# A two-layer graph network on one core: block normalisation of the first layer by groups of ten, inside the block loop

## The chip, the cores and the metric

The kernel runs on 1 core of a Trainium2 chip. The metric is the device time of one launch in microseconds; the number of the kernel before is the median of 3 runs. The profile comes from one further execution of the same program.

## The reference, cut to what matters

There are 6250 nodes with 256 features and 106250 directed edges. The first layer is a message network with a residual update, the second takes a mean over neighbours. A layer norm stands behind each.

```python
# layer 0: messages, summed by node, then the update of each node
msg = silu(concat(x[src], x[dst], d2) @ mW1 + mb1)
msg = silu(layer_norm(msg, ln_g, ln_b) @ mW2 + mb2)
agg = segment_sum(msg, src, 6250)
y = silu(concat(x, agg) @ uW1 + ub1) @ uW2 + ub2
x1 = layernorm(x + (x + y))            # (v - mean) / sqrt(var + eps), per row
# layer 1: mean over neighbours
agg = segment_sum(x1[src], dst, 6250) / max(count, 1)
out = layernorm(x1 + relu(agg @ W.T + b))
```

The change is about the line that makes `x1`.

## The kernel before, in words

The program writes out one instruction stream per engine; semaphores order them, and each engine takes its own stream in order. It has these stages: tables of places and weights, a message loop over 208 groups of four edge tiles (`message_loop`, up to about 2876 us), the block update of layer 0 (to about 3088 us), the gathers and sums of layer 1 (to about 4137 us), and a tail that finishes layer 1 block by block.

The nodes are cut into 50 blocks of 125 rows. In the block update step `q` does, on each engine:

- SP (`load_0`): four loads of 128 KB, one from each table of sums, into one of two buffers; it waits until the sum of block `q - 2` has read the buffer.
- POOL (`copy_x`, L594): copies the block's x for PE to transpose.
- DVE (`block_0`): `add_tables(q)` adds the four tables (L1502, L1507); `hidden(q - 2)` adds the first bias (L1451); `result(q - 5)` adds the second bias (L1458), makes the new row `2x + y` (L1463) and its statistics (L1473).
- PE: transposes of x and agg (L801), the first product (L809), transposes of the hidden row (L818), the second product (L827), for blocks `q`, `q - 1`, `q - 3` and `q - 4`.
- ACT: evictions of the transposes (L1017, L1030) and the Silu (L1024).

The helper `steps` writes out the first and the last steps and puts the middle in a hardware loop, four steps a turn on DVE, ACT and PE. All 50 rows stay on chip in the tile `rows`. When the last statistics are there, `block_scales` makes mean and inverse root for all fifty blocks at once (seven operations and twelve of `inverse_root`, 50 columns wide), `normalise` runs fifty times on DVE (L1495), and SP stores five groups of ten blocks to `x1_tab` (`store`, L471), each group by one DMA of 1120 KB and one of 130 KB, waiting for ten normalised rows before each. POOL then waits for all the stores:

```python
            pool.wait_ge(s_x1st, STORES)
            ...
            for tile in range(TILE_QUADS * QT):
```

Behind that wait POOL issues 832 indirect gathers from `x1_tab` (L604), four tiles to a step of layer 1. DVE clears `rows` behind the same wait (`clear_rows`, L1528). PE sums the gathered rows by node (L855), DVE adds the sums in (L1549). The tail of layer 1 already normalises by groups: `group_scales` after each ten rows on DVE, rows on ACT with a scale and a shift (L1056), the last five on DVE (L1495), and stores to `out`.

Of the kernel before, what the change touches and what calls it, by code (L numbers as in the profile page):

```python
# [14 lines left out]
N = 6250  # L15
D = 256
# [3 lines left out]
LN_EPS = 1e-5  # L20
# [6 lines left out]
NB = 125  # L27
BLOCKS = N // NB
# [24 lines left out]
def gnn(nc, x, src, dst, edge_w, mW1, mb1, ln_g, ln_b, mW2, mb2, uW1, ub1, uW2, ub2, W, b, out):  # L53
# [13 lines left out]
    with ExitStack() as ctx:  # L67
# [3 lines left out]
        def sem(name):  # L71
            return ctx.enter_context(nc.semaphore(name))
# [200 lines left out]
        k = [{n: sem(f"b{l}_{n}") for n in BLOCK} for l in range(2)]  # L273
        s_mean, s_biased, s_shift = sem("s_mean"), sem("s_biased"), sem("s_shift")
# [25 lines left out]
        assert QT * TILE_QUADS >= TILES + 1 and QT * TAIL_QUADS + 2 >= BLOCKS  # L300

# [66 lines left out]
        def _(sp):  # L368
# [98 lines left out]
            steps(sp, BLOCKS, 0, load_0)  # L467
# [4 lines left out]
            for g in range(BLOCKS // GROUP):  # L472
                sp.wait_ge(k[0]["norm"], GROUP * (g + 1))
                store(g, x1_tab[0:N, :], s_x1st)
# [434 lines left out]
        def _(ac):  # L909
# [123 lines left out]
            steps(ac, BLOCKS, 3, block_0, by=4)  # L1033
# [35 lines left out]
        def _(dve):  # L1069
# [384 lines left out]
            def result(q, par, l):  # L1454
                row = rows[0:NB, bass.ds(q, 1), 0:D].rearrange("p a d -> p (a d)")
                if l == 0:
# [4 lines left out]

                    dve.wait_ge(t["xcopy"], q + 1)
# [12 lines left out]
            def block_scales():  # L1475
                dve.wait_ge(t["stat"], BLOCKS)

                nc.vector.tensor_tensor(momb[:, 0], bstb[:, :, 1], bstb[:, :, 4], ALU.subtract).then_inc(t["mom"], 1)
                nc.vector.tensor_tensor(momb[:, 1], bstb[:, :, 1], bstb[:, :, 4], ALU.add).then_inc(t["mom"], 1)
                nc.vector.tensor_tensor(momb[:, 2], bstb[:, :, 2], bstb[:, :, 5], ALU.add).then_inc(t["mom"], 1)  # L1480
                dve.wait_ge(t["mom"], 3)
                nc.vector.scalar_tensor_tensor(out=momb[:, 0], in0=momb[:, 0], scalar=0.25, in1=momb[:, 0],
                                               op0=ALU.mult, op1=ALU.mult).then_inc(t["mom"], 1)
                nc.vector.tensor_scalar(momb[:, 1], momb[:, 1], 0.5, None, ALU.mult).then_inc(t["mom"], 1)
                nc.vector.tensor_scalar(momb[:, 2], momb[:, 2], 1.0 / D, LN_EPS, ALU.mult, ALU.add)\
                    .then_inc(t["mom"], 1)
                dve.wait_ge(t["mom"], 6)
                nc.vector.tensor_tensor(momb[:, 2], momb[:, 2], momb[:, 0], ALU.add).then_inc(t["mom"], 1)
                dve.wait_ge(t["mom"], 7)
                inverse_root(dve, momb[:, 2], [nwb[:, i] for i in range(4)], t["newt"], 0)  # L1490
                dve.wait_ge(t["newt"], NEWTON_OPS)
# [18 lines left out]
            def block_0(q, par):  # L1510
# [60 lines left out]
            def group_scales(g):  # L1571
                own = slice(g * GROUP, (g + 1) * GROUP)
                m, n = 7 * g, g * NEWTON_OPS
                dve.wait_ge(t["stat"], (g + 1) * GROUP)
                nc.vector.tensor_tensor(momb[:, 0, own], bstb[:, own, 1], bstb[:, own, 4], ALU.subtract)\
                    .then_inc(t["mom"], 1)
                nc.vector.tensor_tensor(momb[:, 1, own], bstb[:, own, 1], bstb[:, own, 4], ALU.add)\
                    .then_inc(t["mom"], 1)
                nc.vector.tensor_tensor(momb[:, 2, own], bstb[:, own, 2], bstb[:, own, 5], ALU.add)\
                    .then_inc(t["mom"], 1)  # L1580
                dve.wait_ge(t["mom"], m + 3)
                nc.vector.scalar_tensor_tensor(out=momb[:, 0, own], in0=momb[:, 0, own], scalar=0.25,
                                               in1=momb[:, 0, own], op0=ALU.mult, op1=ALU.mult).then_inc(t["mom"], 1)
                nc.vector.tensor_scalar(momb[:, 1, own], momb[:, 1, own], 0.5, None, ALU.mult).then_inc(t["mom"], 1)
                nc.vector.tensor_scalar(momb[:, 2, own], momb[:, 2, own], 1.0 / D, LN_EPS, ALU.mult, ALU.add)\
                    .then_inc(t["mom"], 1)
                dve.wait_ge(t["mom"], m + 6)
                nc.vector.tensor_tensor(momb[:, 2, own], momb[:, 2, own], momb[:, 0, own], ALU.add)\
                    .then_inc(t["mom"], 1)
                dve.wait_ge(t["mom"], m + 7)  # L1590
# [5 lines left out]
            def whole_row(q):  # L1596
                result(q, q % 2, 1)
                if q % GROUP == GROUP - 1:
                    group_scales(q // GROUP)
# [36 lines left out]
```

## Time and profile before

| | us |
|---|---|
| median of 3 runs (lowest, highest) | 4269.81 (4268.96, 4271.36) |
| the profiled execution, its own time | 4270.8 |
| its span, first to last instruction | 4269.1 |
| PE busy | 3217.0 (75%) |
| DVE busy | 2687.8 (63%) |
| ACT busy | 1508.6 (35%) |
| POOL busy | 2993.0 (70%) |
| mean granted TensorE clock | 0.886 of full speed |

An engine's busy time is summed over the whole span, so its share says little about one stage. PE is the matmuls, PEld the weight loads beside them, DVE is VectorE, ACT ScalarE, POOL GpSimd, SP the queue that issues plain DMAs; a q behind a name means the sequencer of that engine. "arena<-sum" names output and input tiles, L466 is line 466 of the kernel before. In a timeline the bracket says how long the engine stood idle ahead of the instruction and what released it; "issue" means that the profile shows no releaser.

### The profile page before, as it was taken

The page shows a single profiled execution, that of the slowest core. Times are in us where ns is not written, and L with a number is a line of the kernel's source. Part 1 is how long each engine was busy: PE and PEld are TensorE (multiplying, and loading weights), DVE is VectorE, ACT ScalarE, POOL GpSimd, SP SyncE. Part 2 cuts the span into 40 slices and gives each one's busy share as a digit, 9 for nine tenths or more (in the row PEclk, how much of TensorE's full clock was granted, in tenths as well). Part 3 has the DMA queues.
Part 4 walks back from the last instruction along what each step waited for, and adds up shares of the span by engine and source line. Part 5 has one row for each costly group of instructions (what it writes and reads, how often), then busy time and mean ns, then how long its engine had stood idle before and what let it go on. Part 6 is the DMA issues. An engine that isn't in the chain of part 4 may idle for free.

```text
span 4269.1 us, 77955 instructions
## 1 busy us (share of the span) xinstructions
PE 3217.0 (75%) x15999; PEld 2355.7 (55%) x16000; DVE 2687.8 (63%) x12003; ACT 1508.6 (35%) x2737; POOL 2993.0 (70%) x2621
## 2 busy tenths in 40 slices
PE   7667777777777777777777777879577777777776
PEld 3246656666656565666666666658444444444445
DVE  6356666666666666666666666767755554445457
ACT  2224545555554555455554455553200000000005
POOL 0258888888888888888888888761177777777762
PEclk9768999989999989899989999999888888888888
DMA  4665555555555555555555555575433333333333
GB/s 149 191 196 94 93 96 92 95 93 93 95 93 95 93 93 96 93 95 93 95 94 93 95 93 94 82 140 164 142 105 104 105 104 104 104 105 104 104 85 115
DMA packets 336082, 455.19 MB, mean 107 GB/s; under 512 B 53568, under 2 KB 282524, under 8 KB 335772
## 3 DMA queue, kind: packets, MB, share of 16 engines
q0 software_dynamic: 199680, 327.32, 40.9%
q1 hardware_dynamic: 116844, 105.48, 8.5%
q10 hardware_dynamic: 19248, 19.66, 1.3%
q14 instruction: 287, 2.35, 0.2%
q8 instruction: 23, 0.38, 0.0%
HBM read 296.41 MB, written 155.62 MB: 106 GB/s over the span
## 4 chain that ended last, share of the span: by engine, by line
POOL 30%; PE 25%; issue 19%; DMA 16%; DVE 6%; ACT 1%; DVEq 1%; SPq 1%; ACTq 0%; POOLq 0%
POOL sum L574 17%; POOL arena L563 12%; PE ps L855 9%; DMA arena<-x_tab,esrc 9%; DMA sum<-arena,sidx 5%; PE ps L859 3%; PE ps L758 3%; PE ps L809 2%; PE ps L721 2%; PE ps L745 1%; POOL arena L604 1%; DVE arena L1380 1%; PE ps L827 1%; DMA arena<-loc_tab 1%; PE ps L731 1%
## 5 line engine op out<-in xcount | busy, mean ns | idle before, releaser
L574 POOL DMA_INDIRECT sum<-arena,sidx x832 | 1317.6, 1584 | 291.5 <-issue 243.9
L563 POOL DMA_INDIRECT arena<-p_tab,esrc x832 | 812.1, 976 | 447.7 <-issue 416.4
L604 POOL DMA_INDIRECT arena<-x_tab,esrc x832 | 794.0, 954 | 305.9 <-issue 143.8
L855 PE MATMUL ps<-arena 128*125 x1760 | 666.9, 467 | 348.7 <-DMA arena<-x_tab,esrc 299.2
L758 PE MATMUL ps<-w,arena 128*128 128x256 f32 x3328 | 839.3, 385 | 3.9 <-ACT arena L985 3.9
L855 PEld LDWEIGHTS ps<-arena 128*125 128x125 f32 x1760 | 381.3, 227 | 613.2 <-issue 530.1
L1348 DVE TENSOR_TENSOR arena<-ps,arena 128x256 f32 x880 | 373.6, 425 | 549.1 <-DMA arena<-p_tab,esrc 335.2
L1549 DVE TENSOR_TENSOR arena<-ps,arena 125x257 f32 x880 | 374.6, 426 | 508.4 <-PE ps L855 481.5
L758 PEld LDWEIGHTS ps<-w,arena 128*128 128x128 f32 x3328 | 572.9, 192 | 122.1 <-issue 5.0
L731 PE MATMUL ps<-ident,arena 128*128 128x128 f32 x1664 | 271.7, 316 | 459.7 <-DVE arena L1380 459.3
L721 PE MATMUL ps<-arena 128*128 128x256 f32 x1664 | 525.3, 473 | 2.4 <-ACT arena L975 2.2
L745 PE MATMUL ps<-arena 128*128 x2640 | 396.8, 297 | 152.5 <-DVE arena L1348 143.9
L731 PEld LDWEIGHTS ps<-ident,arena 128*128 128x128 f32 x1664 | 210.9, 159 | 539.3 <-DVE arena L1380 409.1
L745 PEld LDWEIGHTS ps<-arena 128*128 128x128 bf16 x2640 | 271.8, 103 | 298.3 <-issue 225.7
L721 PEld LDWEIGHTS ps<-arena 128*128 128x128 f32 x1664 | 392.3, 248 | 70.2 <-issue 4.6
L968 ACT ACTIVATE arena<-ps,gb 128x512 f32<-128x512 f32 x416 | 321.1, 772 | 299.3 <-PE ps L731 298.7
L1041 ACT ACTIVATE arena<-ps 128x250 f32<-128x250 f32 x50 | 18.8, 375 | 1110.2 <-PE ps L875 1108.9
L859 PE MATMUL ps<-identh 128*128 128x512 bf16 x832 | 379.4, 456 | 0.0
L975 ACT ACTIVATE arena<-ps 128x1024 f32<-128x1024 f32 x208 | 212.9, 1023 | 429.0 <-PE ps L759 429.0
L957 ACT ACTIVATE arena<-ps,key 128x128 f32<-128x128 f32 x832 | 237.2, 368 | 279.6 <-PE ps L711 271.1
L1357 DVE BATCH_NORM_STATS2 bst<-arena 128x6 f32<-128x256 f32 x832 | 310.4, 414 | 1.7 <-ACT arena L947 1.7
L1380 DVE TENSOR_SCALAR arena<-arena,mom,nwt 128x256 f32<-128x256 f32 x832 | 300.6, 423 | 7.5
(192 smaller groups left out, 3998.3 us busy)
## 6 DMA issues: line engine op xcount, KB each, us to landing
arena<-loc_tab SPq DMA_DIRECT2D x220, 125.0 KB
arena<-sum SPq DMA_DIRECT2D x200, 128.0 KB, 2.2
sum<-scr ACTq DMA_DIRECT2D x3, 6400.0 KB, 57.7
arena<-p_tab,esrc POOLq DMA_INDIRECT x832
sum<-arena,sidx POOLq DMA_INDIRECT x832, 3.9
arena<-x_tab,esrc POOLq DMA_INDIRECT x832, 2.7
sum<-scr SPq DMA_DIRECT2D x1, 6400.0 KB, 22.1
arena<-x_tab SPq DMA_DIRECT2D x50, 128.0 KB, 2.0
```

The source lines that it names most:

```text
L563: pool.indirect_dma_start(out=ring0[:, tile % RING, :], out_offset=None, in_=p_tab[:, :], in_offset=bass.IndirectOffsetOnAxis(ap=esrc[:, t ...
L574: pool.indirect_dma_start(out=sums[u][:, :], in_=tot[:, par, u, :], in_offset=None, out_offset=bass.IndirectOffsetOnAxis(ap=sidx[:, par, u ...
L604: pool.indirect_dma_start(out=ring[:, tile % LATER_RING, 0:D], out_offset=None, in_=x1_tab[:, :], in_offset=bass.IndirectOffsetOnAxis(ap=e ...
L721: last = nc.tensor.matmul(ps[:, PM + u // 2, u % 2 * D:(u % 2 + 1) * D], same[:, par, u, :], msg[:, par, u, 0:D], start=True, stop=True)
L731: last = nc.tensor.transpose(ps[:, PZ + h, u * P:(u + 1) * P], act[:, par, u, h * P:(h + 1) * P], ident[:, :])
L745: last = nc.tensor.matmul(ps[:, PP + u // 2, u % 2 * D:(u % 2 + 1) * D], hott[:, par, u, :], big[:, bass.ds(blocks_[u], 1), i, :].rearrang ...
L758: nc.tensor.matmul(to, zt[:, par, h, u * P:(u + 1) * P], w2[:, h, :], start=h == 0, stop=False)
L855: nc.tensor.matmul(ps[0:NB, u, 0:CW], same1[:, par, u, :], ring[:, bass.ds(at[u], 1), :].rearrange("p a c -> p (a c)"), start=True, stop=T ...
L859: nc.tensor.matmul(ps[:, PK, :], identh[:, :], identh[:, :].unsqueeze(1).to_broadcast([P, QT, P]), start=True, stop=True)
L1348: nc.vector.tensor_tensor(row, ps[:, PP + u // 2, u % 2 * D:(u % 2 + 1) * D], row, ALU.add)\
L1380: last = nc.vector.tensor_scalar(act[:, par, u, :], act[:, par, u, :], m[:, 4, u:u + 1], nwt[:, par, 3, u:u + 1], ALU.subtract, ALU.mult)
L1549: nc.vector.tensor_tensor(row, ps[0:NB, u, 0:CW], row, ALU.add).then_inc(s["acc"], 1)
```

## The change

The block update normalises by groups of ten blocks while it runs. DVE's steps run over groups (`group_loop`: two groups written out, three in a loop of ten steps a turn, a few steps behind). The twenty small operations that make a group's scale and shift are a generator; from the sixth step of the next group on, each of five steps takes four of them, one between each two parts of the block's work. ACT normalises one row of the group before last at the end of each step. SP stores a group between the loads of tables, from the fourth group on; the last three stores follow the loads. Only the last group's scales stand behind the loop; its rows are shared, five on ACT and five on DVE. The tail of layer 1 uses the same generator in one go.

```diff
+        s_scaled, s_lastnorm = sem("s_scaled"), sem("s_lastnorm")
+        GROUPS = BLOCKS // GROUP
+        LAST_ACT = GROUP // 2
+        def group_loop(eng, lag, step):
+            for q in range(2 * GROUP):
+                step(q, q % GROUP, q // GROUP)
+            with eng.Fori(2, GROUPS) as g:
+                for j in range(GROUP):
+                    step(g * GROUP + j, j, g)
+            for j in range(lag):
+                step(BLOCKS + j, j, GROUPS)
# SP
-            steps(sp, BLOCKS, 0, load_0)
-            for g in range(BLOCKS // GROUP):
-                sp.wait_ge(k[0]["norm"], GROUP * (g + 1))
-                store(g, x1_tab[0:N, :], s_x1st)
+            def load_and_store(q, j, g):
+                load_0(q, j % 2)
+                if j == GROUP // 2 and not (isinstance(g, int) and g < 3):
+                    sp.wait_ge(k[0]["norm"], (g - 2) * GROUP)
+                    store_x1(g - 3)
+            for q in range(3 * GROUP):
+                load_and_store(q, q % GROUP, q // GROUP)
+            with sp.Fori(3, GROUPS) as g:
+                for j in range(GROUP):
+                    load_and_store(g * GROUP + j, j, g)
+            for g in range(GROUPS - 3, GROUPS - 1):
+                sp.wait_ge(k[0]["norm"], (g + 1) * GROUP)
+                store_x1(g)
+            sp.wait_ge(k[0]["norm"], (GROUPS - 1) * GROUP + LAST_ACT)
+            sp.wait_ge(s_lastnorm, GROUP - LAST_ACT)
+            store_x1(GROUPS - 1)
# ACT
-            steps(ac, BLOCKS, 3, block_0, by=4)
+            def normalise_0(q):
+                row = rows[0:NB, bass.ds(q, 1), 0:D].rearrange("p a d -> p (a d)")
+                nc.scalar.activation(row, row, ACT.Identity, bias=shiftb[:, bass.ds(q, 1)],
+                                     scale=nwb[:, 3, bass.ds(q, 1)]).then_inc(t["norm"], 1)
+            def block_and_row(q, j, g):
+                block_0(q, j % 2)
+                if not (isinstance(g, int) and g < 2):
+                    if j == 0:
+                        ac.wait_ge(s_scaled, g - 1)
+                        ac.sem_inc(s_turn_act, 1)
+                    normalise_0((g - 2) * GROUP + j)
+            group_loop(ac, GROUP, block_and_row)
+            ac.wait_ge(s_scaled, GROUPS)
+            for q in range(BLOCKS - GROUP, BLOCKS - GROUP + LAST_ACT):
+                normalise_0(q)
# DVE
-            def result(q, par, l):
+            def result(q, par, l, beside=lambda: None):
                     dve.wait_ge(t["oadd"], q + 1)
+                    beside()
                     dve.wait_ge(t["xcopy"], q + 1)
-            def block_scales():
-                dve.wait_ge(t["stat"], BLOCKS)
...
+            def group_scale_steps(t, g, own, scaled):
+                m, n = 7 * g, g * NEWTON_OPS
+                dve.wait_ge(t["stat"], (g + 1) * GROUP)
+                yield nc.vector.tensor_tensor(momb[:, 0, own], bstb[:, own, 1], bstb[:, own, 4], ALU.subtract)\
+                    .then_inc(t["mom"], 1)
...
+                yield from inverse_root_steps(momb[:, 2, own], [nwb[:, i, own] for i in range(4)], t["newt"], n)
+                dve.wait_ge(t["newt"], n + NEWTON_OPS)
+                yield nc.vector.scalar_tensor_tensor(out=shiftb[:, own], in0=momb[:, 1, own], scalar=-1.0,
+                                                     in1=nwb[:, 3, own], op0=ALU.mult, op1=ALU.mult)\
+                    .then_inc(scaled, 1)
+            AFTER = 5
+            def block_and_scales(q, j, g):
+                late = not (isinstance(g, int) and g < 1)
+                if late and j == AFTER:
+                    scales[0] = group_scale_steps(t, g - 1, bass.ds((g - 1) * GROUP, GROUP), s_scaled)
                 if live(q, BLOCKS):
-                    add_tables(q, par)
+                    add_tables(q, j % 2)
+                next(scales[0], None)
                 if live(q - 2, BLOCKS):
-                    hidden(q - 2, par)
+                    hidden(q - 2, j % 2)
+                next(scales[0], None)
                 if live(q - 5, BLOCKS):
-                    result(q - 5, 1 - par, 0)
-            steps(dve, BLOCKS, 5, block_0, by=4)
-            block_scales()
-            with dve.Fori(0, BLOCKS // GROUP) as g:
-                for j in range(GROUP):
-                    normalise(g * GROUP + j, t["norm"])
+                    result(q - 5, 1 - j % 2, 0, lambda: next(scales[0], None))
+                next(scales[0], None)
+            group_loop(dve, AFTER, block_and_scales)
+            for _ in group_scale_steps(t, GROUPS - 1, slice(BLOCKS - GROUP, BLOCKS), s_scaled):
+                pass
+            for q in range(BLOCKS - GROUP + LAST_ACT, BLOCKS):
+                normalise(q, s_lastnorm)
```

`store_x1(g)` issues the same two DMAs of a group as `store`, with the group's number in a register.

## Rows read from the trace of the kernel before

**Rows 1.** Chain of work that ended last, 3060 to 3140: start us, us, what
```profile
3078.89 8.78 DMA x_tab<-arena
3087.67 2.73 issue
```

**Rows 2.** Timeline of POOL, first and last of the 832 gathers of L604
```profile
3087.93 1.04 POOL L604 DMA_INDIRECT arena<-x_tab,esrc  x1 [52.69 <-DMA x_tab<-arena]
...
4134.24 0.96 POOL L604 DMA_INDIRECT arena<-x_tab,esrc  x1 [0.30 <-PE ps L855]
```

**Rows 3.** Timeline, end of the block update: start us, us, engine, line
```profile
3052.69 0.43 DVE L1473 BATCH_NORM_STATS2 bstb<-arena 125x6 f32<-125x256 f32 x1 [0.16 <-DVE arena L1463]
...
3057.49 16.24 DVE L1495 TENSOR_SCALAR arena<-arena,momb,nwb  x50 [0.43 <-DVE nwb L347]
...
3060.84 21.75 SPq L471 DMA_DIRECT2D x_tab<-arena  x10
```

**Rows 4.** Busy time by stretch: PE, PEld, DVE, ACT, POOL, PE clock, DMA, GB/s
```profile
2900.00:3040.00 140.00, 140.00 (x769) 118.96 (x768) 113.08 (x257) 54.66 (x129) 23.74 (x42) 1.00 0.52 157
3062.00:3084.00 22.00, 0.00 (x0) 0.00 (x0) 13.29 (x46) 0.00 (x0) 0.00 (x0) 0.50 0.93 273
```

**Rows 5.** Timeline, one steady step of the block loop
```profile
3030.34 0.57 PEld L801 LDWEIGHTS ps<-ident,arena 125*128 125x128 f32 x4
...
3030.76 0.42 DVE L1458 TENSOR_TENSOR arena<-ps,arena 125x256 f32<-125x256 f32 x1 [0.19 <-PE ps L827]
...
3031.19 0.59 ACT L1017 ACTIVATE arena<-ps 128x500 f32<-128x500 f32 x1 [0.91 <-PE ps L801]
...
3031.32 0.43 DVE L1463 SCALAR_TENSOR_TENSOR arena<-arena 125x256 f32 x1
...
3032.00 0.43 DVE L1473 BATCH_NORM_STATS2 bstb<-arena  x1 [0.25 <-DVE arena L1463]
...
3033.05 0.42 DVE L1507 TENSOR_TENSOR arena<-arena 125x256 f32<-125x256 f32 x1
...
3033.58 0.57 PEld L801 LDWEIGHTS ps<-ident,arena 125*128 125x128 f32 x4
```

**Rows 6.** Timeline, the first block step
```profile
2881.67 0.42 DVE L1507 TENSOR_TENSOR arena<-arena 125x256 f32<-125x256 f32 x1
...
2882.21 0.50 PEld L801 LDWEIGHTS ps<-ident,arena 125*128 125x128 f32 x3 [15.75 <-issue]
```

**Rows 7.** Timeline, the last group of the second layer
```profile
4254.26 0.43 DVE L1473 BATCH_NORM_STATS2 bstb<-arena 125x6 f32<-125x256 f32 x1 [0.16 <-DVE arena L1469]
...
4257.92 0.17 DVE L1593 SCALAR_TENSOR_TENSOR shiftb<-momb,nwb 125x10 f32<-125x10 f32 x1
...
4258.00 1.70 DVE L1495 TENSOR_SCALAR arena<-arena,momb,nwb 125x256 f32<-125x256 f32 x5
...
4258.12 2.57 ACT L1056 ACTIVATE arena<-arena,shiftb,nwb 125x256 f32<-125x256 f32 x5 [2.93 <-DVE shiftb L1593]
...
4260.72 2.39 SPq L471 DMA_DIRECT2D out_dram<-arena  x2
```

**Rows 8.** Waits of the SP queue: total us, times, longest us
```profile
SPq L466 <- DVE arena L1502: 54.8, 47, 2.1
...
SPq L67 <- DMA out_dram<-arena: 5.6, 1, 5.6
```

**Rows 9.** Timeline, a block step written out behind the loop
```profile
3041.52 0.43 DVE L1473 BATCH_NORM_STATS2 bstb<-arena 125x6 f32<-125x256 f32 x1 [0.16 <-DVE arena L1463]
```

**Rows 10.** Source lines L1473 and L1495, register instructions: ns min/median/max
```profile
L1473 DVEq FUSED_REGOPS  x40: 57/57/65, 2907.1 to 3035.1; - x40
...
L1495 DVEq FUSED_REGOPS  x95: 76/88/117, 3057.3 to 3072.1; - x95
```

**Rows 11.** Waits of DVE, 4134 to 4269
```profile
DVE arena L1469 <- DMA arena<-x_tab: 2.3, 5, 0.9
```

**Rows 12.** Waits of DVE in the message loop, 1000 to 2000
```profile
DVE arena L1348 <- issue: 38.2, 16, 3.3
```

More of the change, by code:

```diff
@@ L471, in store, with store_x1 @@
                     sp.dma_start(by_place(to, g)[a:z], rows[a:z, g * GROUP:(g + 1) * GROUP, 0:D]).then_inc(stored, 16)
-            for g in range(BLOCKS // GROUP):
-                sp.wait_ge(k[0]["norm"], GROUP * (g + 1))
-                store(g, x1_tab[0:N, :], s_x1st)
+            def store_x1(g):
+                base = g * GROUP
+                for a, z in SPLIT:
+                    sp.dma_start(x1_tab[bass.ds(base * NB, GROUP * NB), :].rearrange("(j p) d -> p j d", p=NB)[a:z],
+                                 rows[a:z, bass.ds(base, GROUP), 0:D]).then_inc(s_x1st, 16)
+            def load_and_store(q, j, g):
[14 more added lines that the diff above has]
+            store_x1(GROUPS - 1)
             sp.wait_ge(s_x1st, STORES)
@@ L1473, in result @@
                 nc.vector.bn_stats(bstb[:, bass.ds(q, 1), :].rearrange("p a d -> p (a d)"), row).then_inc(t["stat"], 1)
-            def block_scales():
-                dve.wait_ge(t["stat"], BLOCKS)
[L1478 to L1485, printed above, removed]
-                    .then_inc(t["mom"], 1)
[L1487 to L1491, printed above, removed]
@@ new lines, in inverse_root_steps @@
+            def inverse_root_steps(v, w, sem_, at):
+                yield nc.vector.tensor_scalar(w[2].bitcast(i32), v.bitcast(i32), 1, None, ALU.logical_shift_right)\
+                    .then_inc(sem_, 1)
+                yield nc.vector.tensor_scalar(w[1], v, -0.5, None, ALU.mult).then_inc(sem_, 1)
+                dve.wait_ge(sem_, at + 1)
+                yield nc.vector.tensor_scalar(w[3].bitcast(i32), w[2].bitcast(i32), -1.0, float(MAGIC), ALU.mult, ALU.add)\
+                    .then_inc(sem_, 1)
+                for i in range(NEWTON):
+                    dve.wait_ge(sem_, at + 3 + 3 * i)
+                    yield nc.vector.tensor_tensor(w[2], w[3], w[3], ALU.mult).then_inc(sem_, 1)
+                    dve.wait_ge(sem_, at + 4 + 3 * i)
+                    yield nc.vector.tensor_tensor(w[0], w[2], w[1], ALU.mult).then_inc(sem_, 1)
+                    dve.wait_ge(sem_, at + 5 + 3 * i)
+                    yield nc.vector.scalar_tensor_tensor(out=w[3], in0=w[0], scalar=1.5, in1=w[3], op0=ALU.add,
+                                                         op1=ALU.mult).then_inc(sem_, 1)
@@ L1569, in counts @@
                 nc.vector.reciprocal(cnt[:, 1, a:z], cnt[:, 0, a:z]).then_inc(t["cnt"], 1)
[L1571 to L1590, printed above, removed]
-                inverse_root(dve, momb[:, 2, own], [nwb[:, i, own] for i in range(4)], t["newt"], n)
-                dve.wait_ge(t["newt"], n + NEWTON_OPS)
-                nc.vector.scalar_tensor_tensor(out=shiftb[:, own], in0=momb[:, 1, own], scalar=-1.0, in1=nwb[:, 3, own],
-                                               op0=ALU.mult, op1=ALU.mult).then_inc(s_shift, 1)
             def whole_row(q):
@@ L1598, in whole_row @@
                 if q % GROUP == GROUP - 1:
-                    group_scales(q // GROUP)
+                    g = q // GROUP
+                    for _ in group_scale_steps(t, g, slice(g * GROUP, (g + 1) * GROUP), s_shift):
+                        pass
             for j in range(TAIL + 1):
```

19 lines of the change are left out of this document (18 added, 1 removed).

## The prediction, made before the changed kernel was run

> **What bounds the kernel now.** I read the page first (busy shares and slices), then the chain of work that ended last, then the timeline around the change. On the page no engine is full over the whole span, so the question is which stage the change touches and what follows it. The chain of work gives the answer: around 3079 us it runs through the landing of the last first-layer store, 8.78 us to 3087.67 [rows 1]. The timeline of POOL shows what hangs on it: POOL sat idle 52.69 us and issued its first second-layer gather at 3087.93, released by that store; the 832nd starts at 4134.24 [rows 2]. That is 1046.31 us over 831 intervals, 1.259 us each, of which the instruction is some 0.96: POOL runs without a break, so its end, and the tail after it, move one for one with the first gather.
>
> Between the last block's statistics and that first gather nothing but normalising and storing happens: L1473 starts at 3052.69, the scales for fifty blocks follow, the fifty DVE normalisations take 16.24 us from 3057.49, and the stores start at 3060.84 [rows 3]. The stretch is 3087.93 - 3052.69 = 35.24 us. Most of it is transfer: from 3062 to 3084 the DMA engines were 0.93 busy at 273 GB/s [rows 4].
>
> The block loop before it is bound by PE: PE was busy 140.00 of 140 us at a granted clock of 1.00 (the 2.4 GHz level), DVE 113.08 and ACT 54.66 [rows 4]. But DVE is close. In a steady step the weight loads of L801 start at 3030.34 and 3033.58, a step of 3.24 us. DVE's last sum for that step, L1507, ends at 3033.05 + 0.42 = 3033.47, and L801 starts 0.11 us later [rows 5]. In the first step, where PE had stood idle 15.75 us for the same sum, it took as long, 0.12 us, from the end of L1507 (2882.09) to L801 [rows 6]. So the sum arrives with no slack left. What DVE still has is its wait for PE's L827, 0.19 us a step [rows 5]: its own step is about 3.05 us.
>
> **The end of the stage: what goes.** The change leaves only the last group of ten for the end: its scales on DVE, five rows on ACT, five on DVE, one store of 1.28 MB. The second layer ends with just that work, so its last microseconds price it. There L1473 starts at 4254.26, the last scale L1593 at 4257.92, ACT's five rows run from 4258.12 for 2.57 us beside DVE's five (1.70), and SP issues the store at 4260.72 [rows 7]: 6.46 us. The pair of issues takes 2.39 us [rows 7], and SP then waited 5.6 us for the landing [rows 8]: 8.0. With the 0.26 us from landing to first gather (3087.67 to 3087.93) [rows 1, 2], the stretch becomes 6.46 + 8.0 + 0.26 = 14.7 us instead of 35.2: **-20.5 us**. A second reading agrees: five stores are 6.4 MB, 23.4 us at 273 GB/s, of the 26.83 us from 3060.84 to 3087.67 [rows 1, 3, 4], so 3.4 us is start and acknowledgement, and one group needs 4.7 + 3.4 = 8.1. Were the store of the fourth group still draining, it could be some 2 us later: -18.5 at the other end.
>
> **Scales inside the loop: what comes.** The scales become 20 small operations for each group, 100 in all instead of 19, and 80 of them lie in block steps, four in each of steps 5 to 9 of a group. Group 0's are in the twenty steps now written out; those of groups 1 to 3 run in the hardware loop, where every address is computed by register instructions. No row shows such an operation there, so I bound its price. A small operation behind a long one costs its issue distance: L1593 to the next instruction is 4257.92 to 4258.00, 0.08 us [rows 7]. A register instruction costs about 0.09 where the sequencer has just been held by a wait: the gap before L1473 is 0.25 in the loop, 0.16 where it is written out [rows 5, 9], and the difference is the one register instruction of 57 ns that the loop form carries; L1495, with three dynamic operands, carries about two of 88 ns [rows 10]. Of the four places, three follow a long operation (L1507, L1451, L1473) behind which register work is hidden: 0.08 each. The fourth lies right behind the wait for L1458's result, where nothing hides it: 2 x 0.09 + 0.08 = 0.26. Together 0.50 a step; 0.19 of it goes into the wait for PE that DVE no longer has; 0.31 is late. With no slack at L801, PE pays it: 0.31 x 5 steps x 3 groups = **+4.7 us**. Group 0 pays nothing: written-out steps save two such gaps (some 0.2) and add 0.32, which the 0.19 covers. Bounds: all hidden, 0; nothing hidden, 0.26 at each place, 1.04 - 0.19 = 0.85 a step, 0.85 x 20 = 17 us. I take the value near the low end, since three of four places have 0.42 us of cover.
>
> **ACT** gets 45 rows. One costs 0.59 us, (2.57 - 0.59)/4 = 0.50 when rows follow each other [rows 7]; it stands behind L1030 and ahead of L1017, where ACT waits 0.91 us for PE [rows 5]. Cost 0; without that cover 0.59 a step would reach L1017, and the next to be late would be L809, which needs L1017 only a step later. The new wait for the scales stands ahead of a row and so of the next L1017; it is met, since the group's last scale is issued before the DVE sum that releases PE, and so ACT, in that step. Ten rows of group 3 run while the last steps drain, 5 us of ACT beside some 10 us of PE and DVE.
>
> **SP** now issues two of the five stores between the loads of the tables (the other three after the last load). SP has time: it waited 54.8 us in 47 waits, 1.17 us a step, for buffers [rows 8]. The wait for normalised rows, behind which the next step's loads stand, is met three steps earlier. But 1.28 MB stands in the ring ahead of the next loads for some 4.7 us. In the second layer, where stores are mixed with loads in the same way, DVE's longest wait for a load was 0.9 us [rows 11]. I take 0.5 for each of two stores, **+1.0 us**, with 0 and 1.8 as ends. POOL's queue holds only the copies of x and is not touched.
>
> Sum: -20.5 + 4.7 + 1.0 = -14.8 us. The profiled execution's own time is 4270.8 (span 4269.1 and 1.7 around it), so 4256.0; the median of the runs is 1.0 lower, 4269.81 - 14.8 = **4255.0 us**.
>
> **The rivals.**
> *All hidden.* PE keeps its 3.24 us; the loop costs 0 to 1. For it: three of four places are covered, and the longer loop body turns back every ten steps, not every four. Against: the 0.11 us at L801. Time 4269.8 - 20.5 + 0.5 = 4250.
> *Code is fetched again each turn.* The new DVE loop body has ten steps and twenty small operations. In the message loop, also a long body, L1348 stood 16 times in 1000 us with no releaser but "issue", 38.2 us, 2.4 each [rows 12]. Three turns at 2.4 would add 7.2: 4262, inside "no change". Against: in the block loop of before, four steps a turn, PE stood nowhere, 140.00 of 140 us [rows 4]; the new body is some three times as long, so it stays possible. The Trainium skill (Advanced Engine Details and Errata, ISA Cache) says that an engine's instruction cache has two lines of 256 instructions, which would make a body beyond two lines reload on every turn; no run here has yet shown that this is the cause of those waits. By that rule 60 block and 20 scale instructions with two or three control instructions each, some 240 to 320, would still fit.
> *Loads behind the stores stall DVE by several us each*: two stores at 4 us give 4262. Against: the 0.9 us above.
> *Slower: DVE becomes the bound.* If each small operation waits out its predecessor, its registers and its own write, nothing overlaps. In the second layer 3.23 us pass from the end of the statistics (4254.26 + 0.43) to L1593, 19 operations at 0.17 each [rows 7]; with two to three register instructions exposed (0.18 to 0.27) that is 0.35 to 0.44, at most 1.76 a step and 1.57 beyond the cover, over 20 steps 31 us: 4281. It becomes slower than before when the late part of a step passes 19.5/20 = 0.98 us, slower by 0.2% at 1.40. Against: each is fed by a value made a place earlier, so its wait is over when it comes.
> That the gain doesn't reach the end is excluded by rows 2: POOL never waits after its start.
>
> **How the numbers follow.** A measurement of this kernel can tell some 0.2%, 8.5 us, from no change: 4261.3 to 4278.3 is "same". Chances: forecast (loop +2 to +9) 0.62, all hidden 0.19, code fetch 0.08, loads 0.06, slower 0.05. The forecast and "all hidden" are faster, 0.81, and part of the fetch and load cases, 0.02: faster 0.83; same 0.13, which holds the rest of those and the milder half of DVE's case; slower 0.04. The range leaves out DVE's case and the ends of the others: from 4249, all hidden and the store quick, to 4263, with code fetched or loads late.
>
> **What the changed profile would show.** Right: the first gather about 3073; L1495 on five rows only; ACT's rows in the 0.91 us before L1017; steps of 3.24 us where no scales stand, of about 3.55 where they do, with L801 waiting for L1507; DMA near 270 GB/s for 5 us at the end. Wrong: a gather start before 3069 or after 3081; steps of 3.24 throughout; "issue" ahead of DVE's loop turns; L1502 waiting for the tables; a granted clock under 1.00 in the block loop, which would slow PE itself.

## The result, and the profile after

| | before | after |
|---|---|---|
| median of 20 runs each (lowest, highest), us | 4275.11 (4268.57, 4279.12) | 4263.51 (4255.51, 4268.40) |
| ratio of after to before, 95% interval | | 0.9972 [0.9966, 0.9978] |
| the profiled execution, its own time (its span), us | 4270.8 (4269.1) | 4256.15 (4254.4) |

The change made the kernel faster, by 11.6 us of median where 14.8 was forecast. The median stands 0.5 us above the top of the range, 4263: the kernel before, which the forecast took at 4269.81 from three runs, stands at 4275.11 in these twenty, of which those three are the first.

In the changed kernel the lines have new numbers. On DVE L1578 and L1583 are the sums of the tables (L1502, L1507 before), L1500 adds the first bias (L1451), L1507 the second (L1458), L1513 makes the new row (L1463), L1523 its statistics (L1473), L1571 normalises (L1495), and L1545 to L1565 with L1527 to L1539 are the twenty small operations. On PE L834 is L801. On ACT L1050 is L1017 and L1069 the new row. SP loads on L480 and stores on L489; POOL gathers on L637.

The chain of work that ended last, at the end of the block update of the changed kernel (start us, us, what), answers to [rows 1, 3]:

```profile
3063.95 0.44 DVE bstb L1523
...
3067.61 0.18 DVE shiftb L1565
3067.82 2.58 ACT arena L1069 x5
3070.41 0.33 SPq L489
3070.78 5.84 DMA x_tab<-arena
3076.62 2.73 issue
```

And the first gather, in POOL's timeline, to [rows 2]:

```profile
3076.88 1.04 POOL L637 DMA_INDIRECT arena<-x_tab,esrc  x1 [30.85 <-DMA x_tab<-arena]
```

From the last statistics to the first gather 12.93 us pass, 35.24 before. Five rows on ACT and one store are left in the chain. The store's landing still sets the gathers' start, and POOL issues them as before for 1046.2 us.

Busy time by stretch (columns as in [rows 4]) shows what the block steps pay:

```profile
2900.00:2950.00 50.00, 50.00 (x279) 43.21 (x278) 41.10 (x112) 19.44 (x46) 7.86 (x15) 1.00 0.53 161
2950.00:3000.00 50.00, 49.06 (x270) 41.23 (x269) 41.18 (x111) 25.76 (x60) 8.24 (x15) 1.00 0.56 167
3000.00:3044.00 44.00, 39.94 (x218) 33.22 (x217) 34.62 (x100) 21.28 (x49) 5.88 (x12) 1.00 0.64 191
```

PE, which stood nowhere in [rows 4], is idle 0.94 and 4.06 us in the last two; the granted clock stays at 1.00, the 2.4 GHz level. DVE's timeline of one step with scales, in the hardware loop, against [rows 5]:

```profile
2969.64 0.42 DVE L1583 TENSOR_TENSOR arena<-arena 125x256 f32<-125x256 f32 x1
2969.99 0.17 DVE L1555 TENSOR_SCALAR momb<-momb  x1
2970.06 0.42 DVE L1500 TENSOR_TENSOR arena<-ps,arena 125x256 f32<-125x256 f32 x1
2970.39 0.16 DVE L1557 TENSOR_SCALAR momb<-momb  x1
2970.47 0.42 DVE L1507 TENSOR_TENSOR arena<-ps,arena 125x256 f32<-125x256 f32 x1
2971.01 0.17 DVE L1560 TENSOR_TENSOR momb<-momb  x1
2971.15 0.57 DVE L1513 SCALAR_TENSOR_TENSOR arena<-arena 125x256 f32 x1
2971.97 0.43 DVE L1523 BATCH_NORM_STATS2 bstb<-arena  x1 [0.25 <-DVE arena L1513]
...
2972.38 0.69 DVE L1578 TENSOR_TENSOR arena<-arena 125x512 f32<-125x512 f32 x1
2973.10 0.42 DVE L1583 TENSOR_TENSOR arena<-arena 125x256 f32<-125x256 f32 x1
...
2983.08 0.69 DVE L1578 TENSOR_TENSOR arena<-arena 125x512 f32<-125x512 f32 x1 [0.31 <-issue]
```

From L1583 to L1583 the step is 3.46 us instead of 3.24, and the wait for PE ahead of L1507 has gone. Three of the four small operations, behind long ones, lengthen the way by 0.07 to 0.08: L1583 to L1500, L1500 to L1507 and L1523 to L1578 are 0.42, 0.41 and 0.41, against 0.33 to 0.35 in the step behind the turn, which has none. The fourth, L1560, stands right behind the wait for L1507's sum: L1507 to L1523 takes 1.50 us, in [rows 5] 3032.00 - 3030.76 = 1.24. The 0.26 is the forecast's to the hundredth, though not quite by its working: the operation starts 0.12 us behind L1507's end, and L1513, 0.14 behind the start of the small one, runs 0.57 us instead of 0.43 (the kernel with written-out steps, below, parts the operation from its registers). The last row is the loop's turn.

The two stores inside the loop show in the timeline where a load is late:

```profile
2995.76 1.04 SPq L489 DMA_DIRECT2D x_tab<-arena  x2
...
2997.01 9.09 SPq L480 DMA_DIRECT2D arena<-sum  x10
...
2998.04 0.59 ACT L1050 ACTIVATE arena<-ps 128x500 f32<-128x500 f32 x1 [0.43 <-PE ps L834]
...
3004.40 0.69 DVE L1578 TENSOR_TENSOR arena<-arena 125x512 f32<-125x512 f32 x1 [1.40 <-DMA arena<-sum]
...
3005.79 0.31 PEld L834 LDWEIGHTS ps<-ident,arena 125*128 125x128 f32 x3 [2.14 <-issue]
```

DVE waits 1.40 us for a load that stands behind 1.28 MB of store in SP's ring (its queue of transfers), PE starts its step late, and the second store does the same (1.46). ACT's row fits: L1050 still waits for PE, 0.43 us instead of 0.91.

The starts of L834's first weight load give the length of each step in the changed kernel: 3.24 us without scales (3.37 and 3.11 where PE's loop turns); 3.34, 3.14, 3.24, 3.24, 3.42, 3.08 over the scales of group 0 and the step behind them; 3.83, 3.45, 3.62, 3.16, 4.02, 3.08 over group 1; 5.36, 3.13, 3.56, 3.45, 4.07, 3.08 and 5.24, 3.45, 3.43, 3.32 over groups 2 and 3, whose first steps also meet a store. Before, one step in four was 3.58 and the next 3.08: a turn of the four-step loop lost 0.19 us.

### The profile page after: what moved, and what is told of

Same layout as the page of the kernel before. It is cut to its first block, busy times and chain, and to the rows that moved or that the text cites. A ratio compares the mean times of both kernels' runs of the same rounds, so it can differ in the third digit from the quotient of the medians.

```text
span 4254.4 us, 77768 instructions
## 1 busy us (share of the span) xinstructions
PE 3224.8 (76%) x15999; PEld 2359.0 (55%) x16000; DVE 2678.3 (63%) x12039; ACT 1530.2 (36%) x2782; POOL 2990.4 (70%) x2621
## 4 chain that ended last, share of the span: by engine, by line
POOL 31%; PE 24%; issue 19%; DMA 15%; DVE 7%; ACT 1%; SPq 1%; DVEq 1%; ACTq 0%; POOLq 0%
POOL sum L607 18%; POOL arena L596 12%; PE ps L888 9%; DMA arena<-x_tab,esrc 9%; DMA sum<-arena,sidx 3%; PE ps L892 3%; PE ps L791 3%; PE ps L842 2%; PE ps L754 2%; PE ps L778 1%; POOL arena L637 1%; DMA arena<-loc_tab 1%; DVE arena L1429 1%; DVE arena L1397 1%; DMA arena<-p_tab,esrc 1%
## 5 line engine op out<-in xcount | busy, mean ns | idle before, releaser
L637 POOL DMA_INDIRECT arena<-x_tab,esrc x832 | 793.9, 954 | 284.1 <-issue 139.0
```

The lines of the kernel that those rows point to most:

```text
L637: pool.indirect_dma_start(out=ring[:, tile % LATER_RING, 0:D], out_offset=None, in_=x1_tab[:, :], in_offset=bass.IndirectOffsetOnAxis(ap=e ...
```

## The experiments

In what follows "the stretch" is the time from the first block step (first weight load of the transposes) to the first gather of layer 1. It is 205.7 us before and 189.3 after. Each kernel was run 5 to 11 times, beside 9 to 17 runs of the kernel before. An experiment's edit is to the changed kernel where nothing else is said.

**The change again, and the kernel before against itself.** The first, second and fourth are unedited copies of the changed kernel, the third of the kernel before.

> The changed kernel once more. In the first pair of profiles the stretch from the first block step (first weight load of the first transposes) to the first second-layer gather fell from 205.7 to 189.3 us, 16.4 less, while the medians of 20 runs fell by 11.6. Theory A, chance in the other stages: the stretch is again 189 to 190 us, the message loop ends somewhere within 5 us of 2879, and the time is 11 to 17 us under before. Theory B, the change costs something in other stages: the stretch is the same, but the message loop or the tail is again longer than in before's profile by about 5 us and the time again only some 12 us under before.

> The changed kernel unaltered, a third set of pairs against the kernel before. If the forecast's sum of 14.8 us is right and the level of the whole program moves by some us from execution to execution, the ratio lies near 0.9965 (between 0.9958 and 0.9972); if the gain were 11.6 us, as the first set of pairs gave, it lies at 0.9970 to 0.9976.

> The kernel before against itself. If the level of the whole program moves by itself, the ratio lies within 0.001 of 1 but need not be 1.0000 (up to 4 us), single executions spread over some 10 us, and the profile's message loop, 2692.6 us in the first profile, may come out anywhere from 2692 to 2704. Rival (the changed kernel slows the unchanged message loop): the loop stays at 2692 to 2694 here, and only profiles of changed kernels show 2696 and more.

> The changed kernel beside it, a fourth ratio. If the change is worth the 16.4 to 16.8 us of its stretch, 0.9961 within 0.0012; if the first set's 11.6 us was right, 0.9973.

| | median of it, of before, us | ratio | stretch | message loop |
|---|---|---|---|---|
| first set | 4263.51, 4275.11 | 0.9972 [0.9966, 0.9978] | 189.3 | 2695.8 |
| a1 | 4254.27, 4270.42 | 0.9962 [0.9948, 0.9975] | 188.9 | 2692.7 |
| a2 | 4253.09, 4269.83 | 0.9955 [0.9941, 0.9969] | 189.2 | 2697.3 |
| a3 | 4254.80, 4268.43 | 0.9965 [0.9954, 0.9976] | 188.6 | 2693.9 |
| before itself | 4270.23, 4268.43 | 1.0003 [0.9994, 1.0012] | 205.4 | 2698.2 |

The stretch agrees within 0.7 us in all profiles of one program. The message loop (first gather to last sum added), whose code the change leaves alone, was 2692.6 in the first profile of the kernel before, 2698.2 in its second, and up to 2703.7 in other kernels here; the spans of the two profiles of before differ by 6.9 us. So this level moves by itself, and the rival that the change slows the message loop falls. The gathers of layer 1 move with it: first to last they took 1046.3 and 1048.7 us in the two profiles of before, 1046.2 and 1049.1 in the changed kernel's first and a2's. What moves the level was not found. The ratio of a2 lies just under the 0.9958 to 0.9972 expected of it.

**The stores.** Three edits: both in-loop stores moved behind the loads (stores_after_loads); the two issued by ACT's own queue, at the same step of ACT (stores_on_act); and cut into ten stores of two blocks, one at every second step (small_stores).

```diff
-                if j == GROUP // 2 and not (isinstance(g, int) and g < 3):
-                    sp.wait_ge(k[0]["norm"], (g - 2) * GROUP)
-                    store_x1(g - 3)
# small_stores, in its place (store_rows(first, n) stores n blocks):
+                if j % 2 and not (isinstance(g, int) and g < 3):
+                    sp.wait_ge(k[0]["norm"], q - 29)
+                    store_rows(q - 31, 2)
# stores_on_act: in ACT's block_and_row, behind the row, the same two DMAs
+                    ac.wait_ge(k[0]["norm"], (g - 2) * GROUP)
+                    for a, z in SPLIT:
+                        ac.dma_start(x1_tab[...], rows[a:z, ...]).then_inc(s_x1st, 16)
```

> The changed kernel with all five stores issued after the last load of tables. Theory (loads stand behind the store in the ring): DVE's two waits of about 1.4 us for tables in steps 36 and 46 vanish, steps 35 and 45 fall from 5.3 us to some 3.6, and the stretch from first block step to first gather falls from 189.3 by 3 to 4, since the three early groups (3 x 4.7 us of transfer from about 3040) are out before the last group is ready. Rival (those steps are long for the small operations, and a transfer at the end costs more): the block steps stay as they are, and the stretch grows by 0 to 5 us since three groups are then sent at the end.

> The changed kernel, with the two stores inside the loop issued by ACT's own queue instead of SP's. Theory (order in the ring): the loads of the next step stand behind 1.28 MB only because they share SP's ring; from another ring they come in time, DVE's waits of 1.4 us for loads and the steps of 5.2 us vanish, about 3 us less, though ACT's 1 us of issuing may make its next eviction late by up to 0.6 us. Rival (bandwidth): the 16 DMA engines are what both share; the waits of 1.2 to 1.5 us for loads stay whichever queue issues, and the steps at a store stay at 5 us or more.

> The changed kernel, with the two stores of ten blocks inside the loop cut into ten stores of two blocks, one at every second step; 256 KB at a time. Theory (what is late is a load that shares the DMA engines with 1.28 MB; 512 KB of loads and 128 KB of store in 3.24 us are 198 GB/s, under the 270 seen at the end): no step of 5 us is left, the stretch from the first block step to the first gather falls from 189 to about 186. Rival (each store costs, whatever its size, since SP's two issues of about 1 us use up its 1.17 us of waiting a step): loads come late by 0.3 to 0.5 us at most of the ten stores, and the stretch stays at 189 or grows.

Behind the loads: 4250.32 us, 0.9951 [0.9938, 0.9965], stretch 186.0; the two long steps fall from 5.36 and 5.24 to 3.87 and 3.69. So the stores cost 1.49 + 1.55 = 3.0 us in the first profile (2.5 to 3.0 over the four of the changed kernel), and all five fit behind the loads: the end stays at 12.96 us. From ACT's queue: 4259.38 us, 0.9974 [0.9964, 0.9984], stretch 192.1. The step that was late before is 3.87 there too. But ACT stores 7.8 us later than SP did, counted from the first block step, and two steps on its timeline has the wait again, longer:

```profile
3004.25 1.30 ACTq L1080 DMA_DIRECT2D x_tab<-arena  x2
...
3005.22 13.54 SPq L480 DMA_DIRECT2D arena<-sum  x14
...
3012.81 0.69 DVE L1587 TENSOR_TENSOR arena<-arena 125x512 f32<-125x512 f32 x1 [2.43 <-DMA arena<-sum]
```

The steps there are 6.08 and 4.55 us, and 5.78 at the second store. The loads were in another ring, and were late by more: the order in SP's ring is not the cause, or not alone; the rival, that loads and store share the DMA engines, fits both kernels (here the engines were 0.93 busy, at 280 GB/s, from 3005 to 3009). In small pieces: 4251.63 us, 0.9955 [0.9941, 0.9968], stretch 185.9, though the same rows are stored within the same twenty steps. The timeline of its first pieces:

```profile
3000.32 0.94 SPq L489 DMA_DIRECT2D x_tab<-arena  x2
...
3001.13 0.68 DVE L1578 TENSOR_TENSOR arena<-arena 125x512 f32<-125x512 f32 x1
...
3002.00 3.66 SPq L481 DMA_DIRECT2D arena<-sum  x5
...
3004.43 0.69 DVE L1578 TENSOR_TENSOR arena<-arena 125x512 f32<-125x512 f32 x1
```

No L1578 of the steady steps waits for a load, and from the fourth on every step is that of the kernel with the stores behind the loads, to 0.02 us. So the cost came with the size of a piece, and not with the bytes as such.

**The scales.** Two edits: DVE's block steps written out, so that no address needs a register (dve_written_out); and, with the loop kept, the operation behind the wait for L1507's sum moved one place on, behind L1513 (other_place).

```diff
# dve_written_out
+            if whole:
+                for q in range(BLOCKS + lag):
+                    step(q, q % GROUP, q // GROUP)
+                return
-            group_loop(dve, AFTER, block_and_scales)
+            group_loop(dve, AFTER, block_and_scales, whole=True)
# other_place, in result(), layer 0
                     dve.wait_ge(t["oadd"], q + 1)
-                    beside()
                     dve.wait_ge(t["xcopy"], q + 1)
                     nc.vector.scalar_tensor_tensor(out=row, ...).then_inc(t["res"], 1)
+                    beside()
```

> The changed kernel with all of DVE's block steps written out, no hardware loop, so that addresses are constants; the same operations in the same places. Theory (register instructions behind waits are the price of the scales): the excess of steps 25 to 29, 35 to 39, 45 to 48 over 3.24 us, some 1.7 a group without the stores' part, falls to that of steps 15 to 19, about 0.1, and the stretch of 189.3 falls by 4 to 5 us. Rival (the operations themselves take DVE's time): the excess stays above 1 us a group and the stretch falls by less than 1.5.

> The changed kernel, with the one small operation that stood right behind the wait for L1507's sum moved one place on, between L1513 and the statistics, where a long operation stands directly ahead of it. Theory (register instructions cost where the sequencer has just waited): 1.50 us from the start of L1507 to the statistics become about 1.3, and the steps with scales in the hardware loop shrink by 0.15 to 0.2 us each, 15 steps, 2 to 3 us in all. Rival (a small operation between two dependent long ones costs the same anywhere, for its own 0.08 us and the longer operation behind it): the distance stays at 1.45 to 1.55, nothing is gained.

Written out: 4252.25 us, 0.9959 [0.9945, 0.9973], stretch 185.9. All steps with scales are 3.24 us (3.33 and 3.15 at a turn of PE's loop), except the two at a store, 5.24 and 5.78, where DVE now waits 1.81 and 2.52 us for the load: part of what the scales gave back went into that wait, and the stretch fell by 3.4 us, not the 4 to 5 expected. Its DVE timeline, a step without scales and one with them:

```profile
2990.37 0.42 DVE L1511 TENSOR_TENSOR arena<-ps,arena 125x256 f32<-125x256 f32 x1 [0.38 <-PE ps L864]
...
2991.41 0.43 DVE L1527 BATCH_NORM_STATS2 bstb<-arena 125x6 f32<-125x256 f32 x1 [0.16 <-DVE arena L1517]
...
3008.41 0.42 DVE L1511 TENSOR_TENSOR arena<-ps,arena 125x256 f32<-125x256 f32 x1
3008.87 0.17 DVE L1541 TENSOR_TENSOR nwb<-nwb 125x10 f32<-125x10 f32 x1
...
3009.53 0.43 DVE L1527 BATCH_NORM_STATS2 bstb<-arena 125x6 f32<-125x256 f32 x1 [0.16 <-DVE arena L1517]
```

L1511 is L1507 here, and L1527 takes the statistics. Between them pass 1.04 us without the small operation and 1.12 with it: the operation costs 0.08 in the very place where the loop pays 0.26, and the other 0.18 went with the loop's register instructions, as the forecast's 2 x 0.09 + 0.08 had it.

Other place: 4253.07 us, 0.9956 [0.9942, 0.9970], stretch 188.2. Its DVE timeline:

```profile
2975.53 0.43 DVE L1507 TENSOR_TENSOR arena<-ps,arena 125x256 f32<-125x256 f32 x1
2976.10 0.43 DVE L1511 SCALAR_TENSOR_TENSOR arena<-arena 125x256 f32 x1
2976.45 0.36 DVE L1559 TENSOR_TENSOR momb<-momb  x1
2976.78 0.43 DVE L1522 BATCH_NORM_STATS2 bstb<-arena  x1
...
2978.78 0.42 DVE L1507 TENSOR_TENSOR arena<-ps,arena 125x256 f32<-125x256 f32 x1
```

L1507 to the statistics is 1.25 us instead of 1.50, a step is 3.25, and group 1's excess over 3.24 falls from 1.72 us to 0.41 (steps of 3.29, 3.23, 3.41, 3.08, 3.76 and 3.08). The same operation, with the same registers, costs nothing in the gap that the statistics had to wait out anyway. In a loop, then, its place decides.

That only 1.1 us of the stretch was won (189.3 to 188.2) has its reason at the second store. There DVE came earlier and waited longer for the load, 2.32 us; PE stood 2.11 us, and the step behind it took 4.76 us. The busy time by stretch (columns as in [rows 4]) shows why:

```profile
3040.00:3044.00 4.00, 2.86 (x15) 2.12 (x13) 1.53 (x6) 1.76 (x4) 0.62 (x1) 1.00 0.81 241
3044.00:3047.00 3.00, 2.04 (x9) 1.77 (x10) 2.82 (x11) 0.89 (x2) 0.67 (x1) 0.80 0.47 144
3047.00:3050.00 3.00, 3.00 (x11) 2.35 (x11) 1.60 (x5) 0.87 (x2) 0.00 (x0) 0.63 0.48 154
```

The 0.80 and 0.63 are means: behind the stop the granted clock stood at its 1.2 GHz level from 3045.79 to 3049.20, 3.41 us, and then again at 2.4 GHz. The eight products of L842 ran 3.25 us in that step instead of 1.89. The step of 4.55 us with the stores on ACT has the same clock, 0.53 from 3013.5 to 3016 and 0.82 from 3016 to 3019, after PE had stood 2.54 us. In the changed kernel, where PE stood 1.74 us for its late load, the clock stayed at 1.00. But the length of the stop does not decide alone: with DVE written out PE stood 2.19 us at the second store, with the stores on ACT 2.35 us at theirs, and in both the clock stayed at 1.00, as this row from behind the 2.19 us shows:

```profile
3038.00:3041.00 3.00, 3.00 (x18) 2.60 (x17) 2.84 (x10) 1.52 (x5) 0.40 (x1) 1.00 0.56 164
```

What decides was not found.

**Both.** The stores behind the loads together with DVE written out (both); the same with PE's block steps written out too (pe_too); the stores behind the loads together with the other place, loops kept (place_and_stores); and "both" with the last group's store cut in two (last_in_two):

```diff
# pe_too
-            steps(pe, BLOCKS, 4, block_0, by=4)
+            for q in range(BLOCKS + 4):
+                block_0(q, q % 2)
# last_in_two
-            sp.wait_ge(k[0]["norm"], (GROUPS - 1) * GROUP + LAST_ACT)
-            sp.wait_ge(s_lastnorm, GROUP - LAST_ACT)
-            store_x1(GROUPS - 1)
+            for sem_, count, row in ((s_lastnorm, GROUP - LAST_ACT, BLOCKS - GROUP + LAST_ACT),
+                                     (k[0]["norm"], (GROUPS - 1) * GROUP + LAST_ACT, BLOCKS - GROUP)):
+                sp.wait_ge(sem_, count)
+                # two DMAs of the five rows from row on
```

> All five stores behind the loads of tables, and DVE's block steps written out. Theory: the two costs inside the block loop are independent, so both go: every step is 3.24 us, with none of the 5.2 to 5.8 us steps at a store; the stretch from the first block step to the first gather falls from 189 us to about 182.5, 6.5 less than the changed kernel, ratio to the kernel before about 0.9950. Rival: what the stores leave free is taken by the longer end (five groups to store behind the loop, the first four while steps drain), so that the stretch stays at 185 to 186 and the ratio is that of either edit alone.

> As the kernel with both edits (stores behind the loads, DVE written out), and PE's block steps written out as well instead of four a turn. Theory: a turn of PE's loop costs 0.19 us (3.6 and 3.08 instead of twice 3.24); twelve turns, so about 2 us less than with both edits alone, and all steps 3.24. Rival: code that runs once has to be fetched, some 6 thousand instructions are new to the queue, and PE shows waits with no releaser of 2 us or so every few steps: slower than with both edits by 5 us or more.

> Stores behind the loads, and the operation moved between L1513 and the statistics, with the hardware loops kept. Theory (the two costs are separate): 186 us of stretch less the 3 x 1.15 us that the other place saved in a group: 182.6, within 1.5 of the kernel with DVE written out, ratio about 0.9948. Rival (the first step of each group, whose cost is the loop's turn and the first three operations, keeps what it cost): 184 to 185, ratio 0.9952 or more.

> As the kernel with both edits, and the last group's store cut in two: DVE's five rows go when DVE is done, ACT's five behind them. Theory (the last store's 5.84 us is mostly transfer, about 4.7 us for 1.28 MB): the first half starts 1.0 us earlier, so the landing and the first gather come about 1 us earlier, a stretch of 180.3. Rival (the time of a store is mostly start and acknowledgement, or the second pair of issues costs 1 us): no gain, 181 to 182.

| | median, us | ratio | stretch | its first five steps |
|---|---|---|---|---|
| both | 4246.58 | 0.9942 [0.9929, 0.9956] | 181.3 | 13.19 |
| pe_too | 4247.56 | 0.9944 [0.9930, 0.9958] | 182.5 | 14.41 |
| place_and_stores | 4248.81 | 0.9943 [0.9930, 0.9957] | 182.9 | 13.88 |
| last_in_two | 4244.71 | 0.9940 [0.9926, 0.9953] | 181.0 | 14.13 |

The first five steps, in which the first tables arrive, vary by themselves (13.49 to 14.28 us in the profiles of the kernel before and of the changed kernel), so stretches are compared less these. "Both" saves 7.3 us of 175.4 (189.3 - 13.86), what scales and stores cost together. PE written out gains nothing, 168.1 in each: where DVE leaves slack, PE's turn of 3.33 us is followed by 3.15. The theory that a turn costs 0.19 falls for PE. Nor did fresh code cost anything: behind the first steps all are 3.24. The other place with the loops kept stays 0.9 us behind "both" (169.0), the first and last steps of its groups. And cutting the last store shortens the end from 12.9 to 11.7 us, as its chain shows:

```profile
3053.67 0.44 DVE bstb L1527
...
3057.54 2.58 ACT arena L1073 x5
...
3060.13 1.31 SPq L510
...
3061.48 3.63 DMA x_tab<-arena
3065.11 2.73 issue
```

The second half lands 5.0 us after ACT's last row instead of 6.2. This is the fastest version, though the four ratios here do not tell these kernels from one another.

**Sharing alone.** The kernel before, with only its fifty normalisations shared, 25 rows on ACT and 25 on DVE, and the stores left at the end:

```diff
+            ac.wait_ge(s_scaled, 1)
+            for q in range(BLOCKS):
+                if q % GROUP >= GROUP // 2:
+                    nc.scalar.activation(rows[0:NB, q, 0:D], ..., bias=shiftb[:, q:q + 1], scale=nwb[:, 3, q:q + 1])
# DVE
-                for j in range(GROUP):
+                for j in range(GROUP // 2):
```

> The kernel before with one part alone: scales for all fifty blocks at the end as before, but of each ten rows five are normalised by ACT and five by DVE, so that the fifty rows take some 8 to 12 us and not 16.2; no scales, rows or stores in the block loop. Theory (transfer is what the end waits for, 23.4 us of 26.8): 0 to 3 us faster than before. Rival (normalising is what the end waits for): 5 to 8 us faster.

It took 4272.86 us, 1.0001 [0.9992, 1.0010], and a stretch of 206.5, of which its first five steps have 1.2 more than before's; the end alone is 34.75 us instead of 35.24. Its first store is issued 7.29 us behind the last statistics instead of 8.15, and the landing comes 27.19 behind that instead of 26.83. The end of before was bound by its 6.4 MB of stores, as the forecast read it; the normalising was hidden behind them.

## Why the steps of the prediction held and its number did not

Term by term, in the first pair of profiles:

| term | forecast, us | measured, us |
|---|---|---|
| end, last statistics to first gather | -20.5 | 12.93 - 35.24 = -22.3 |
| scales, groups 1 to 3 (measured with the ten-step loop's turns) | +4.7 | 1.72 + 1.72 + 0.93 = +4.4 |
| scales, group 0, written out | 0 | 0.0 |
| stores in the loop | +1.0 | 1.49 + 1.55 = +3.0 |
| ACT's rows | 0 | 0 |
| DVE's loop turns every ten steps, not four | not in the sum | 9 x -0.19 = -1.7 |
| first five steps | not in the sum | 13.86 - 13.61 = +0.25 |
| the stretch | -14.8 | 189.3 - 205.7 = -16.4 |

The mechanism held, but that the sum came within 1.6 us of the stretch is partly luck: the end saved 1.8 us more than forecast and the turns, not in the sum, 1.7, while the stores cost 2.0 more.

**The step that failed** is the last one, "the median of the runs is 1.0 lower, 4269.81 - 14.8 = 4255.0". It takes the level of the whole program from three runs and puts what that level may move by at nothing; the range is made of the unknown costs of the block update alone. The three runs lay within 2.4 us; the twenty lie within 10.6, with their median 5.3 us higher. So of the 8.5 us between 4255.0 and 4263.51, 5.3 are the level, and 3.2 that this set moved by 11.6 and not by 14.8. Neither alone leaves the range (4275.11 - 14.8 = 4260.3, 4269.81 - 11.6 = 4258.2); together they do, by 0.5. The 3.2 are not a term of the sum, as far as the runs show: the three later sets moved 16.2, 16.7 and 13.6 us, and the stretch itself by 16.4. Of the move, 14.8 us is 0.9965 of 4269.81: the first set's interval ends just above that at 0.9966, and so leaves out the stretch's 16.4 us too; the three later intervals hold 0.9965, and their medians, 4254.27, 4253.09 and 4254.80, lie within 2 us of the forecast. Why the first set moved 11.6 us is not settled. In its pair of profiles the first block step came 5.4 us later after than before; but in the second profile of before it came 7.4 us later with no change. The tail behind the last gather was 134.9 and 132.3 us in the two profiles of before, 129.6 to 134.0 in the four of after: a small gain there, where the change uses the new generator too, is not excluded.

**The end** was mis-sized in one term. Statistics to issue is 3070.41 - 3063.95 = 6.46, exactly the forecast's. Issue to landing was priced at 8.0 from the store to the output in the second layer [rows 7, 8], and is 6.2 here. The forecast's DMA rate holds: the stretch of the last store moves its 1.28 MB in some 5 us, most of it at 263 to 357 GB/s.

**The scales** went as worked out: four places with 0.08 behind long operations and 0.26 behind the wait, less the 0.19 of slack, 0.31 a step; measured 1.72/5 = 0.34. The mean hides that a middle step pays 0.21 (3.45), while the first (3.83) and the last with the loop's turn (4.02) pay more. The rival "all hidden" falls, since the steps of group 1, which meet no store, are longer by just that; "DVE becomes the bound" falls with 0.34 a step against its 0.98.

**The stores** were the term furthest off: 1.5 each, not 0.5, though within the 1.8 that the forecast kept as the upper end. L1502 waiting for the tables, which the forecast names as a sign of being wrong, showed in the two waits of L1578. The price was taken from the second layer, "DVE's longest wait for a load was 0.9 us"; there the page's DMA issues have 50 loads of 128 KB for the 50 blocks, here 200, which is a likely reason but was not tested by itself. The rival with loads that stall DVE by 4 us each is the farther off: 3.0 us in all against its 8.

**Code fetched again** falls: at the two turns of the ten-step loop DVE stood 0.31 and 0.27 us with no releaser but "issue", not 2.4, and between 2984 and 3060, which holds the second turn, the trace has no packet of an instruction queue. A turn of the loop has 182 DVE instructions in the trace, fewer than the 240 to 320 that the forecast estimated. The Trainium skill (Advanced Engine Details and Errata, ISA Cache) gives an engine's instruction cache two lines of 256 instructions. That a body within them stays is an inference from it, with which the trace agrees: the 182 would fit, and nothing was loaded again at the second turn.

## What to carry to other kernels

Work moved off the end of a stage into a loop is paid where that loop has no slack: find the instruction the bounding engine waits for, and put each small operation into a gap that a dependent pair must wait out anyway, not right behind the wait (0.25 us a step here). A large store among loads cost 1.5 us here; cut into pieces, so that a step's loads and its share of the store fit the DMA rate together, or put behind the loads, it cost nothing, and moving it to another queue did not help. And the range of a forecast of 0.3% needs a term for the level of the program itself, which three close runs do not show.

## What the runs showed of the hardware

A long DVE operation started 0.14 us behind a small one ran 0.57 us instead of 0.43, so a small operation's time shows partly in its successor; in the other place it was the small one whose record grew, to 0.36 from 0.17. Loads that shared the engines with a store issued from another engine's queue were later (2.43 us) than loads behind it in one ring (1.40). The granted clock stood at its 1.2 GHz level for 3.41 us after PE had stood 2.11 us in the middle of full work, so that a late load cost about 1.5 us again in the next step; after stops of 2.19 and 2.35 us in two other kernels it did not fall. And a turn of a hardware loop that costs DVE 0.19 us costs PE nothing when the next step has slack to catch up.
